# A cross-attention and mixture-of-experts layer: second biases added in the tiles and by GpSimd, K's second plane repeated by DMA

## The chip, the cores and the metric

One core of one Trainium2 chip runs the whole layer in one launch. The metric is the device time of a run in microseconds (us), as the median of several runs. Differences under 0.2% can't be told from no change for this kernel.

## What is computed

Eight batch elements, each with 512 query rows of 256 and 1024 context rows of 192; everything is float32.

```
x = x + tanh(g_xattn) * (attention(layernorm(x), ctx) @ Wo + bo)        # 8 heads of 64
xf = layernorm(x)                                                       # 4096 tokens of 256
scores = softmax(xf @ gate_w.T);  w, idx = top_k(scores, 2);  w = w / (sum(w) + 1e-20)
y  = sum over the two chosen experts e:  w_e * (relu(xf @ w1[e].T + b1[e]) @ w2[e].T + b2[e])
y  = y + relu(xf @ ws1.T + bs1) @ ws2.T + bs2                           # the shared expert
x = x + tanh(g_ffn) * y
```

The change is about b2 (one row of 256 for each of 8 experts), bs2 (one row of 256), and about how K is laid out for the scores.

## The kernel before, in words

The program is written per engine, with its order fixed by hand and semaphores between the engines. It has three stages.

**Elements.** A loop (`Fori`, one pass of it an element) takes the batch elements one after the other. An element is four windows, w = 0 to 3, one for each pair of heads; a window has 16 steps, t = 0 to 15, one for each 128 context rows of each of the two heads. A step on TensorE is one score product (`score_step`, L1152 and L1153, two matmuls) and the product of an earlier step with V (`pv_step`). Everything else is put between these steps at fixed places (w, t): the products that make Q and K of the next window (`q_product` at t = 0, `k_product` at t = 2 and 5), the row maxima of the next window (`max_scores`, t = 8 to 15, reduced by VectorE in `row_max`, L738), and the work on the element before: output projection (`out_product`, L1137), second layernorm, routing (`route`, 12 parts), the shared expert (`first_product`, L1221, and `second_product`, L1232 and L1233), and the scattering of its rows to the experts' slots in DRAM by GpSimd (`scatter`, L414).

K lies in `k2[p % 2][e]`, one tensor for each head of a pair, with two planes of 1024 columns. Plane 0 holds the head's 64 rows in rounded form and in the other 64 partitions the rest that the rounding left (`k_low`, L727). Plane 1 holds the same 64 rounded rows again, and one row of -1 that subtracts the row maximum. ScalarE writes both planes of a head with one copy from PSUM, 64 partitions by 1024 elements (`k_out`, L530); two heads and two halves make four copies in a window. SyncE's queue carries the loads, the stores and the moves of the row maxima (`max_to_row`), in the order in which they are written down.

The second bias of all experts is added on TensorE. `route` parts 10 and 11 make a table of weights `comb` (a column for each of 8 experts, and a ninth of ones), `turn_weights` transposes it in four pieces (L1214), ScalarE copies it to `combT` (L581), and `second_product` ends each sum of 256 columns with one more product, `combT` with `b2r`, the nine bias rows (L1233). A float32 product counts as two matmul instructions here. `add_shared` on VectorE (L858) then adds the result times tanh(g_ffn) to `x1`.

**The turn.** After the last element the same steps run for the last group of 512 tokens with nothing beside them: layernorm, routing, shared expert, `slots`, eight scatters (L414), and `tables` on VectorE, which says which tile belongs to which expert. SyncE loads a tile's 128 rows (`load_tile`, L356) only when all scatters have landed.

**Tiles.** 72 tiles of 128 rows, a loop with two tiles in a pass. For tile j TensorE runs, in this order, `tile_first(j + 1)` (L1336), `tile_in(j + 2)` (transposes, L1328), `tile_turn(j)` (L1344) and `tile_second(j - 1)` (L1352). VectorE runs `weigh_tile(j + 1)` (L1028 to L1033), `hidden_tile(j + 1)` (L1023: adds b1 of the tile's expert, whose number is first looked up by `value_load`, L1020) and `result_tile(j - 1)` (L1044: the result times the row's weight). `hid` has one buffer: `hidden_tile(j + 1)` waits for `tile_turn(j)`, and `tile_first(j + 2)` waits for `hidden_tile(j + 1)`, which empties its bank. GpSimd adds each tile's rows to the output with an indirect DMA (L489).

## Time and profile before

| | us |
|---|---|
| median of 3 runs | 1615.13 (1613.94 to 1615.74) |
| the profiled execution, its own time | 1611.54 |
| its span, first to last instruction | 1609.6 |
| start, before the first score step | 0 to 41.5 |
| elements | 41.5 to 1242 |
| the turn | 1242 to 1297.7 |
| tiles | 1297.7 to 1609.6 |

The profiled execution is 0.2% faster than the median of the runs. PE is TensorE's matmuls and PEld its weight loads, DVE is VectorE, ACT ScalarE, POOL GpSimd, SP SyncE; a "q" behind an engine's name is its sequencer. Matmuls are pipelined, and the end of one is modelled, so the distance between the starts of two of them, or of their weight loads, is the better measure of what they cost.

### The profile page before, as it was taken

How to read it: one execution, taken by the hardware profiler on the slowest of the kernel's cores; microseconds unless marked ns; L12 is line 12 of the kernel's file. 1: busy time of each engine (PE TensorE's matmuls, PEld its weight loads, DVE VectorE, ACT ScalarE, POOL GpSimd, SP SyncE). 2: the span in 40 equal slices, each digit the busy share in tenths (PEclk: the TensorE clock that was granted, in tenths of full speed). 3: DMA queues.
4: the chain of work that ended last, by engine and by line, in shares of the span. 5: the costliest groups of instructions: out<-in, count | busy, mean ns of one | idle time of the engine just before them, and what ended most of it. 6: DMA issues, size and time to landing. Idle time of an engine off the chain costs nothing.

```text
span 1609.6 us, 25151 instructions
## 1 busy us (share of the span) xinstructions
PE 1536.8 (95%) x5912; PEld 1083.0 (67%) x5913; DVE 900.5 (56%) x2025; ACT 850.1 (53%) x1510; POOL 610.8 (38%) x556
## 2 busy tenths in 40 slices
PE   4999999999999999999999999999998789999997
PEld 3666776677677667766776677667765557677775
DVE  7567567556755674567466657665652433443433
ACT  3677666556755675666566665656664112222221
POOL 2234333434343335334433533343335324444444
PEclk9999999999999999999999999999999799999999
DMA  4000000100010001000100110010004633333432
GB/s 121 19 9 14 27 14 14 41 27 13 13 40 27 13 13 66 13 0 28 52 13 0 40 40 13 0 40 27 1 1 152 211 83 62 63 63 63 65 61 34
DMA packets 50782, 64.25 MB, mean 40 GB/s; under 512 B 15641, under 2 KB 40354, under 8 KB 50594
## 3 DMA queue, kind: packets, MB, share of 16 engines
q1 hardware_dynamic: 36002, 45.47, 9.3%
q0 software_dynamic: 13440, 16.96, 6.1%
q10 hardware_dynamic: 1280, 1.19, 0.3%
q8 instruction: 17, 0.28, 0.1%
q14 instruction: 43, 0.35, 0.1%
HBM read 40.18 MB, written 24.32 MB: 40 GB/s over the span
## 4 chain that ended last, share of the span: by engine, by line
PE 80%; issue 7%; ACT 6%; DVE 5%; POOL 1%; DMA 0%; ACTq 0%; POOLq 0%; DVEq 0%; SPq 0%
PE psMS L1128 9%; PE bank L1170 9%; PE bank L1336 8%; PE bank L1352 8%; PE bank L1152 6%; PE bank L1153 5%; PE bank L1221 4%; PE bank L1137 4%; PE bank L1090 3%; PE bank L1232 3%; PE bank L1178 3%; PE bank L1175 3%; PE bank L1174 3%; PE bank L1344 2%; ACT probs L563 2%
## 5 line engine op out<-in xcount | busy, mean ns | idle before, releaser
L423 POOL TENSOR_TENSOR p_lo<-probs,p_hi 128x512 fp32r<-128x512 f32 x256 | 334.8, 1309 | 673.7 <-PE bank L1170 463.2
L563 ACT ACTIVATE probs<-bank 128x512 f32<-128x512 f32 x512 | 297.0, 599 | 255.5 <-PE bank L1153 241.1
L738 DVE TENSOR_REDUCE mhalf<-psMS 128x1 f32<-128x512 f32 x512 | 329.2, 685 | 146.9 <-PE psMS L1128 145.1
L1152 PE MATMUL bank<-q,k 128*128 128x512 f32 x512 | 261.5, 511 | 6.3 <-issue 2.7
L1170 PE MATMUL bank<-probs,v 128*128 128x512 f32 x512 | 261.2, 591 | 0.0
L1128 PE MATMUL psMS<-k,q 128*128 128x512 f32 x512 | 217.1, 499 | 5.7 <-DVE mhalf L738 2.6
L1153 PE MATMUL bank<-q,k 128*128 128x512 f32 x512 | 201.7, 394 | 0.0
L1128 PEld LDWEIGHTS psMS<-k,q 128*128 128x128 f32 x512 | 151.7, 309 | 66.8 <-DVE mhalf L738 23.5
L565 ACT ACTIVATE p_hi<-bank 128x512 fp32r<-128x512 f32 x256 | 152.9, 597 | 0.0
L1152 PEld LDWEIGHTS bank<-q,k 128*128 128x128 f32 x512 | 97.2, 190 | 76.0 <-issue 40.1
L530 ACT CAST k<-bank 64x1024 fp32r<-64x1024 f32 x128 | 129.0, 1008 | 34.3 <-PE bank L1106 32.8
L1336 PE MATMUL bank<-w,xsT 128*128 x288 | 137.4, 600 | 2.8 <-DVE hid L1023 1.9
L727 DVE TENSOR_TENSOR k<-bank,k 64x512 fp32r<-64x512 f32 x128 | 88.1, 689 | 90.3 <-ACT k L530 89.3
L1352 PE MATMUL bank<-w,hidT 128*128 x576 | 136.4, 380 | 1.1 <-ACT hidT L653 0.8
L759 DVE RECIPROCAL rden<-denp 128x128 f32<-128x128 f32 x128 | 115.2, 929 | 23.9 <-ACT denp L557 22.9
L489 POOL DMA_INDIRECT out<-ys,home_i x72 | 112.1, 1558 | 40.8 <-issue 39.2
L1153 PEld LDWEIGHTS bank<-q,k 128*128 128x128 f32 x512 | 96.6, 189 | 40.1 <-issue 28.7
L653 ACT ACTIVATE hidT<-bank 128x512 f32<-128x512 f32 x72 | 43.0, 597 | 134.3 <-PE bank L1352 134.3
L1352 PEld LDWEIGHTS bank<-w,hidT 128*128 128x128 f32 x576 | 103.8, 190 | 12.8 <-issue 1.7
L1170 PEld LDWEIGHTS bank<-probs,v 128*128 128x128 f32 x512 | 96.2, 188 | 22.3 <-issue 0.2
L1023 DVE TENSOR_TENSOR hid<-bank,b1r 128x512 f32<-128x512 f32 x72 | 49.8, 692 | 108.5 <-PE bank L1344 103.6
L1178 PE MATMUL bank<-p_lo,v_hi 128*128 128x512 f32 x256 | 102.1, 399 | 0.6 <-POOL p_lo L423 0.6
(187 smaller groups left out, 2246.9 us busy)
## 6 DMA issues: line engine op xcount, KB each, us to landing
xs<-slots_dram SPq DMA_DIRECT2D x72, 130.5 KB, 2.1
ctx_raw<-in_ctxT SPq DMA_DIRECT2D x8, 512.0 KB, 3.5
xin<-in_x SPq DMA_DIRECT2D x8, 512.0 KB, 4.0
x<-in_x SPq DMA_DIRECT2D x8, 512.0 KB, 3.3
out<-x SPq DMA_DIRECT2D x8, 512.0 KB, 2.7
w<-in_w1T SPq DMA_DIRECT2D x8, 512.0 KB, 7.9
w<-in_w2T SPq DMA_DIRECT2D x8, 512.0 KB, 9.9
ctx_raw<-in_ctxT SPq DMA_DIRECT2D x14, 256.0 KB, 3.8
```

The lines of the kernel that those rows point to most:

```text
L423: nc.gpsimd.tensor_tensor(p_lo[:, s % 2, :], probs[:, s % NP, :], p_hi[:, s % NP, :].bitcast(F32), ALU.subtract).then_inc(p_lo_ok, 1)
L530: nc.scalar.copy(k2[p % 2][e][rows, :, cols], ps[rows, :].unsqueeze(1) .broadcast_to([DH, 2, 512])).then_inc(k_sb, 1)
L563: nc.scalar.activation(probs[:, s % NP, :], psS[s % 2][:], ACT.Exp, scale=SCALE).then_inc(exp_done, 1)
L565: nc.scalar.activation(p_hi[:, s % NP, :], psS[s % 2][:], ACT.Exp, scale=SCALE).then_inc(p_hi_ok, 1)
L738: nc.vector.reduce_max(mhalf[:, h % 2, half, t:t + 1], psMS[:, 512 * half:512 * half + 512], AX.X).then_inc(mx_done, 1)
L1128: nc.tensor.matmul(psMS[:, cols], q2[p % 2][e][:, 0, t::TT], k2[p % 2][e][:, 0, cols], start=True, stop=True).then_inc(ms_full, 1)
L1152: nc.tensor.matmul(psS[s % 2][:], k[:, 0, cols], q[:, 0, :], start=True, stop=False)
L1153: nc.tensor.matmul(psS[s % 2][:], k[:, 1, cols], q[:, 1, :], start=False, stop=True).then_inc(s_full, 1)
L1170: nc.tensor.matmul(psO[0][:], beside_ones(v), probs[:, s % NP, :], start=(c == 0), stop=(c == CC - 1)).then_inc(pv_done, 1)
L1178: nc.tensor.matmul(psO[1][:], beside_ones(v_hi), p_lo[:, s % 2, :], start=False, stop=(c == CC - 1)).then_inc(pv_done, 1)
L1336: last = nc.tensor.matmul(psH[:], xsT[:, c, :], w1[:, bass.ds(e, 1), c, :].rearrange("p a f -> p (a f)"), start=(c == 0), stop=(c == DCH - 1))
L1352: last = nc.tensor.matmul(psY[:, 0:D], hidT[:, f, :], w2[:, bass.ds(e, 1), f, :].rearrange("p a d -> p (a d)"), start=(f == 0), stop=(f == ...
```

## The change

- The nine bias rows no longer go through TensorE: `turn_weights`, `weights_turned`, `comb`, `combT`, `pick` and L1233 go, and the two instructions in `route` that made the table.
- The shared bias is multiplied by tanh(g_ffn) once, at the start (`tgbs`), and GpSimd adds it to `x1` in every element but the first at (w, t) = (2, 2), long after the second layernorm has read `x1` (`add_bias`, an instruction of 128 partitions by 1024 elements); for the last group after its eight scatters. `add_shared` waits for it.
- b2 of all experts is broadcast to 128 partitions once (1 MB, after the last output projection). VectorE gets one more instruction for each tile, `bias_tile`: the row's weight times the bias of the tile's expert, 128 by 256, with a lookup of the expert's number. `result_tile` then multiplies and adds in one instruction instead of multiplying.
- `k_out` copies a head's 64 rows to plane 0 alone (64 by 512), and SyncE repeats them in plane 1 with a DMA from SBUF to SBUF, four of 128 KB in a window. `score_step` waits for them at the start of each head. In SyncE's order they stand behind the loads of w = 0 and ahead of `store_x1`, of the loads of the next context and of `max_to_row`.

```diff
             sp.dma_start(bs1c[:], bs1).then_inc(late_in, 16)
-            sp.dma_start(b2r[0:E, :], b2).then_inc(late_in, 16)
-            sp.dma_start(b2r[E:E + 1, :], bs2.rearrange("(a d) -> a d", a=1)).then_inc(late_in, 16)
+            sp.dma_start(tgbs[:], bs2.partition_broadcast(P)).then_inc(late_in, 16)
...
+            def repeat_k(b, p, half):
+
+                cols = slice(512 * half, 512 * half + 512)
+                for e in range(2):
+                    rows = slice(DH * e, DH * e + DH)
+                    sp.wait_ge(k_sb, 2 * ((b * PAIRS + p) * KH + half) + e + 1)
+                    sp.dma_start(k2[p % 2][e][rows, 1, cols].bitcast(F32), k2[p % 2][e][rows, 0, cols].bitcast(F32)
+                                 ).then_inc(k_again, 16)
...
                     if w == 0 and not last:
                         load_x(b + 1)
+                    if ahead:
+                        for half in range(KH):
+                            repeat_k(nb, np_, half)
                     if w == PAIRS - 1 and not first:
                         store_x1(b - 1)
...
+            sp.wait_ge(out_full, 2 * BATCH)
+            sp.dma_start(b2r[:], b2.rearrange("e d -> (e d)").partition_broadcast(P)
+                         .rearrange("p (e d) -> p e d", d=D)).then_inc(w_late_in, 16)
...
+            def add_bias(g):
+                pool.wait_ge(tgbs_ok, 1)
+                pool.wait_ge(b_xn, g * TT + TT)
+                nc.gpsimd.tensor_tensor(x1[:], x1[:], tgbs[:, :].unsqueeze(1).broadcast_to([P, TT, D]), ALU.add
+                                        ).then_inc(xbias_ok, 1)
...
+                        if (w, t) == B_BIAS and not first:
+                            add_bias(b - 1)
...
             for k in range(2 * TT):
                 scatter(GROUPS - 1, k)
+            add_bias(GROUPS - 1)
...
                 for e in range(2):
                     rows = slice(DH * e, DH * e + DH)
-                    nc.scalar.copy(k2[p % 2][e][rows, :, cols], ps[rows, :].unsqueeze(1)
-                                   .broadcast_to([DH, 2, 512])).then_inc(k_sb, 1)
+                    nc.scalar.copy(k2[p % 2][e][rows, 0, cols], ps[rows, :]).then_inc(k_sb, 1)
...
-            def weights_turned(g):
-                act.wait_ge(cT_full, g + 1)
-                nc.scalar.copy(combT[:], psW[JOB["cT", 0]][0:E + 1, :]).then_inc(cT_sb, 1)
...
-                    nc.vector.tensor_tensor(pick[:], chosen[:], over_last(wn[:].rearrange(by_choice), E), ALU.mult
-                                            ).then_inc(g_step, 1)
...
-                    dve.wait_ge(g_step, k + 15)
-                    nc.vector.tensor_tensor(comb[:, :, 0:E], pick[:, 0, :, :], pick[:, 1, :, :], ALU.add
-                                            ).then_inc(comb_ok, 1)
...
                 dve.wait_ge(f2_full, 2 * g + j + 1)
+                dve.wait_ge(xbias_ok, g + 1)
...
+            def bias_tile(j, i):
+                e = dve.value_load(tile_e_i[0:1, bass.ds(j, 1)], min_val=0, max_val=E - 1)
+                dve.wait_ge(w_sum, j + 1)
+                need(dve, c_y, j - 1)
+                nc.vector.tensor_scalar(bias[i][:], b2r[:, bass.ds(e, 1), :].rearrange("p a d -> p (a d)"),
+                                        weight[:, bass.ds(j, 1)], None, ALU.mult).then_inc(c_bias, 1)
...
-                dve.wait_ge(w_sum, j + 1)
-                nc.vector.tensor_scalar(ys[i][:], psY[:, 0:D], weight[:, bass.ds(j, 1)], None, ALU.mult).then_inc(c_y, 1)
+                dve.wait_ge(c_bias, j + 1)
+                nc.vector.scalar_tensor_tensor(ys[i][:], psY[:, 0:D], weight[:, bass.ds(j, 1)], bias[i][:], ALU.mult,
+                                               ALU.add).then_inc(c_y, 1)
...
             with dve.Fori(3, TILES - 2, 2) as j:
                 for i in range(2):
                     weigh_tile(dve.snap(j + i + 1), i)
+                    bias_tile(dve.snap(j + i), 1 - i)
                     hidden_tile(dve.snap(j + i + 1))
                     result_tile(dve.snap(j + i - 1), i)
...
                     pe.wait_ge(k_lo_ok, 4 * (b * PAIRS + h // 2) + 4)
+                    pe.wait_ge(k_again, 16 * 4 * (b * PAIRS + h // 2 + 1))
...
-            def turn_weights(g):
-                pe.wait_ge(comb_ok, g + 1)
-                ps = job("cT", 0, cT_sb, g + 1)
-                for t in range(TT):
-                    last_one = nc.tensor.transpose(ps[0:E + 1, t * P:t * P + P], comb[:, t, :], ident[:])
-                last_one.then_inc(cT_full, 1)
...
-                pe.wait_ge(cT_sb, g + 1)
...
                     for f in range(FC):
-                        nc.tensor.matmul(ps[:, i * D:i * D + D], hT[:, f, mine], ws2[:, f, :], start=(f == 0), stop=False)
-                    last_one = nc.tensor.matmul(ps[:, i * D:i * D + D], combT[:, mine], b2r[:], start=False, stop=True)
+                        last_one = nc.tensor.matmul(ps[:, i * D:i * D + D], hT[:, f, mine], ws2[:, f, :],
+                                                    start=(f == 0), stop=(f == FC - 1))
...
-B_CT, B_RANK, B_SLOTS = (2, 11), (2, 14), ((2, 15), (3, 0), (3, 1), (3, 2))
+B_BIAS, B_RANK, B_SLOTS = (2, 2), (2, 14), ((2, 15), (3, 0), (3, 1), (3, 2))
```

## Rows read from the trace of the kernel before

**Rows 1.** The page: busy time of the engines, share of the span, instructions.
```profile
PE 1536.8 (95%) x5912; PEld 1083.0 (67%) x5913; DVE 900.5 (56%) x2025; ACT 850.1 (53%) x1510; POOL 610.8 (38%) x556
```

**Rows 2.** Instructions by line: busy us, mean ns | idle before, who ended it.
```profile
L530 ACT CAST k<-bank 64x1024 fp32r<-64x1024 f32 x128 | 129.0, 1008 | 34.3 <-PE bank L1106 32.8
...
L540 ACT CAST q<-bank 64x512 fp32r<-64x512 f32 x64 | 37.2, 581 | 1.6
...
L1233 PE MATMUL bank<-b2r,combT 9*128 9x256 f32 x64 | 22.2, 426 | 0.0
...
L401 POOL TENSOR_TENSOR x<-x,tgbo 128x1024 f32<-128x1024 f32 x8 | 19.1, 2392 | 13.6 <-DMA x<-in_x 13.6
```

**Rows 3.** Timeline of weight loads around one `second_product`: start, us, idle before.
```profile
761.83 1.48 PEld L1232 LDWEIGHTS bank<-ws,hT 128*128 128x128 f32 x7 [0.24 <-issue]
...
766.93 0.19 PEld L1153 LDWEIGHTS bank<-q,k 128*128 128x128 f32 x1
```

**Rows 4.** The same around one `out_product`.
```profile
816.73 3.46 PEld L1137 LDWEIGHTS bank<-wo,oT 128*128 128x128 f32 x16
...
820.43 0.19 PEld L1153 LDWEIGHTS bank<-q,k 128*128 128x128 f32 x1
```

**Rows 5.** The same at one `turn_weights`.
```profile
736.25 0.56 PEld L1214 LDWEIGHTS bank<-ident,comb 128*9 128x9 f32 x4
```

**Rows 6.** Waits over the whole run: us in total, times, longest.
```profile
PEld bank L1152 <- ACT probs L563: 27.5, 36, 0.9
...
PEld bank L1221 <- DVE k L727: 6.3, 6, 1.0
```

**Rows 7.** Timeline of TensorE at the first K copies of window 1.
```profile
837.40 1.02 PE L1170 MATMUL bank<-probs,v 128*128 128x512 f32 x2
...
838.49 0.39 PE L1153 MATMUL bank<-q,k 128*128 128x512 f32 x1
838.73 1.02 PE L1170 MATMUL bank<-probs,v 128*128 128x512 f32 x2
...
840.18 0.39 PE L1153 MATMUL bank<-q,k 128*128 128x512 f32 x1
```

**Rows 8.** Waits of weight loads in one pass of the loop, 700 to 854.8.
```profile
PEld psMS L1128 <- DVE mhalf L738: 3.6, 11, 0.9
```

**Rows 9.** Line L743: ns min/median/max, first and last start.
```profile
L743 DVE TENSOR_TENSOR mcol<-mhalf x64: 161/164/1280, 39.2 to 1209.2; 128x4 fp32r<-128x4 f32 x64
```

**Rows 10.** Timeline at the start of window 2.
```profile
868.48 1.01 POOL L396 TENSOR_TENSOR rstd<-vare,minus_half 128x4 f32<-128x4 f32 x1
...
872.11 1.38 DVE L691 TENSOR_SCALAR xin<-xin,mean,rstd 128x256 f32<-128x256 f32 x4
```

**Rows 11.** Timeline of one tile in the loop of tiles.
```profile
1431.34 0.48 DVE L1044 TENSOR_SCALAR ys<-bank,weight 128x256 f32<-128x256 f32 x1 [0.89 <-PE bank L1352]
...
1432.31 0.16 DVE L1033 TENSOR_TENSOR weight<-picked 128x1 f32 x1
...
1433.37 1.56 POOL L489 DMA_INDIRECT out<-ys,home_i  x1 [0.53 <-issue]
...
1433.81 0.69 DVE L1023 TENSOR_TENSOR hid<-bank,b1r 128x512 f32<-128x512 f32 x1 [1.33 <-PE bank L1344]
...
1434.94 0.41 PEld L1336 LDWEIGHTS bank<-w,xsT 128*128 128x128 f32 x2
```

**Rows 12.** Line L1020, the lookup of a tile's expert in VectorE's queue.
```profile
L1020 DVEq TENSOR_LOAD <-tile_e_i x72: 299/305/1036, 1298.1 to 1592.2; - x72
```

**Rows 13.** Timeline of the turn: scatters beside the tables, then the first tile.
```profile
1287.12 0.98 POOL L414 DMA_INDIRECT slots_dram<-rows,slot_i  x1 [0.31 <-issue]
1287.19 0.19 DVE L1005 TENSOR_SCALAR tile_e<-tile_e 128x72 f32<-128x72 f32 x1
...
1292.21 0.96 POOL L414 DMA_INDIRECT slots_dram<-rows,slot_i  x1 [0.30 <-issue]
...
1297.71 0.28 PEld L1328 LDWEIGHTS bank<-ident,xs 128*128 128x128 f32 x2 [5.59 <-issue]
```

More of the change, by code:

```diff
@@ L189, in flamingo_layer @@
         b1r = sb("b1r", [P, E, FF])
+        b2r = sb("b2r", [P, E, D])
         cnt = sb("cnt", [P, E])
@@ L215, in flamingo_layer @@
         hidT = sb("hidT", [P, FC, P])
+        bias = [sb(f"bias{i}", [P, D]) for i in range(2)]
         ys = [sb(f"ys{i}", [P, D]) for i in range(2)]
@@ L313, in max_to_row @@
                 sp.dma_start(to.rearrange("o (p t) -> o p t", t=TT), mcol[:, h % 2, :].bitcast(F32)).then_inc(m_row[h % 2], 16)
+            def repeat_k(b, p, half):
[5 more added lines that the diff above has]
+                                 ).then_inc(k_again, 16)
             def element(b, first, last):
                 for w in range(PAIRS):
+                    ahead = not (last and w == PAIRS - 1)
+                    nb, np_ = (b, w + 1) if w < PAIRS - 1 else (b + 1, 0)
                     if w == 0 and not first:
@@ L327, in element @@
                     for e in range(2):
-                        if not (last and w == PAIRS - 1):
-                            max_to_row(b if w < PAIRS - 1 else b + 1, 2 * ((w + 1) % PAIRS) + e)
+                        if ahead:
+                            max_to_row(nb, 2 * np_ + e)
+            for half in range(KH):
+                repeat_k(0, 0, half)
             for e in range(2):
@@ L865, in gate_and_counts @@
                 nc.vector.tensor_copy(count[:], count_i[:]).then_inc(tgbo_ok, 1)
+                dve.wait_ge(late_in, 16 * N_LATE)
+                nc.vector.tensor_scalar(tgbs[:], tgbs[:], tg[:, 1:2], None, ALU.mult).then_inc(tgbs_ok, 1)
                 dve.wait_ge(tok_ok, 1)
@@ L950, in _ @@
             element(0, True, False)
-            dve.wait_ge(init, 13)
+            dve.wait_ge(init, 12)
             with dve.Fori(1, BATCH - 1) as b:
@@ L1050, in _ @@
                 hidden_tile(j)
+            for j in range(2):
+                bias_tile(j, j)
             weigh_tile(2, 0)
@@ L1054, in _ @@
             weigh_tile(3, 1)
+            bias_tile(2, 0)
             hidden_tile(3)
@@ L1059, in _ @@
                     weigh_tile(dve.snap(j + i + 1), i)
+                    bias_tile(dve.snap(j + i), 1 - i)
                     hidden_tile(dve.snap(j + i + 1))
                     result_tile(dve.snap(j + i - 1), i)
+            bias_tile(TILES - 1, (TILES - 1) % 2)
             for j in range(TILES - 2, TILES):
@@ L1294, in _ @@
             pe.wait_ge(late_in, 16 * N_LATE)
-            pe.wait_ge(init, 13)
+            pe.wait_ge(init, 12)
             with pe.Fori(1, BATCH - 1) as b:
```

29 lines of the change are left out of this document (10 added, 19 removed).

## The prediction, made before the changed kernel ran

> **What bounds the kernel.** I read the page first, then the groups by line, the waits, and last the timeline of the stretches that the change touches. TensorE is busy 95% of the span, no other engine over 56% [rows 1]. So work taken from ScalarE, VectorE or GpSimd is worth only the waits of TensorE that it ends, while work taken from TensorE among the elements is worth its full distance in the queue. In the tiles the reader should look at the order of one tile: each engine waits for TensorE there, and VectorE has one short slack that the change uses (below).
>
> **TensorE's bias products.** By the group L1233 is 64 instructions and 22.2 us [rows 2], but ends of matmuls are modelled, so I measure distances. One call of `second_product` takes 766.93 - 761.83 = 5.10 us from its second weight load to the load of L1153 behind the next score product [rows 3]. `out_product` is the same 16 instructions of 256 columns without bias products: 820.43 - 816.73 = 3.70 from its first load to that of L1153, and less one load distance (3.46 / 16 = 0.22) 3.48 [rows 4]. The difference, 1.62 us, is what four bias instructions and the restarts behind them cost a call. The loop of elements has seven groups with two calls each: 14 x 1.62 = **22.7 us**. The eighth group lies in the turn, off the path (below). The four transposes cost 0.56 a group [rows 5], 3.9 for seven. They stand at (2, 11), where VectorE reduces row maxima and is nearly full, so I take **3.0**, with 0 and 3.9 as bounds. Nothing else waits on these products: `add_shared` gets its input earlier.
>
> **ScalarE's K copies.** A copy of 64 by 1024 takes 1.01 us, one of 64 by 512 of the same kind (Q) 0.58 [rows 2]. Each half's pair of copies gets 2 x 0.43 = 0.85 shorter, and what stands behind it in ScalarE's queue is the exponential that a score product waits for. 36 waits of weight loads for it sum to 27.5 us [rows 6], but a weight load that waits lies partly beside the matmul before it. In such a case the distance from L1170 to L1153 is 840.18 - 838.73 = 1.45, where the step before has 838.49 - 837.40 = 1.09 [rows 7]: a wait of 0.93 costs 0.36, so 0.57 of each is covered. 27.5 - 36 x 0.57 = 7.0, and since waits under 0.57 cost nothing rather than less than nothing, about **8.0 us**. A copy pair shorter by 0.85 ends all of it. The bound below is 0, if VectorE is late next. That engine's work in the first half of a window hangs on the same copies: L1221 waits 6.3 us in six places for `k_low` [rows 6], by the same cover 6.3 - 6 x 0.57 = **2.9**. In window 1 VectorE works without a gap from `k_low` to the row maxima, and TensorE then waits for these (3.6 us of such waits in a pass, the longest 0.9 [rows 8]). There VectorE starts up to 0.8 earlier; I take 0.36 more for each of seven elements, **2.5**, bounds 0 and 5. At the very start four K copies stand ahead of the Q copies for which TensorE waits: at most 4 x 0.43 = 1.7, of which I take **1.1**, as the second pair also waits for its own product.
>
> **The repeats by DMA.** The copies end at about step 3 and step 6, and the repeats are needed at the next window's step 0, some 10 steps of over 1.5 us later. A transfer of a few us is hidden there, and what SyncE has behind it in w = 1 to 3 (the context's load, `store_x1`, the row maxima) is itself needed at step 8 or later. Cost 0; with the cover gone it would be some us at each of 32 windows.
>
> **GpSimd's shared bias.** The instruction is that of L401: 2.39 us [rows 2]. In window 2 GpSimd comes to it right behind L396, which ends at 869.49, so it would end at about 871.9. VectorE's next instructions from SBUF to SBUF, L691, begin at 872.11 [rows 10]. That matters because such an instruction can be held by GpSimd's: L743 usually takes 0.16, but up to 1.28, when `p_low` runs beside it [rows 9]. Here it just passes: cost 0, at the most 2.4 x 7 = 17. The next work of GpSimd, `p_low` at step 8, is over ten us away. The Trainium skill ("SBUF — State Buffer", section "Who interferes with whom") calls this an exclusive lock for the whole instruction, held by whichever began first; the trace's 1.28 beside 0.16 agrees.
>
> **The turn.** The scatters end at 1292.21 + 0.96 = 1293.17 and the first tile's transposes start at 1297.71 [rows 13]. Between them lie the last scatter's landing and the load of the tile. `add_bias` behind the scatters ends at about 1295.6, and two `add_shared` of some 0.75 after it at 1297.1, just ahead of 1297.7. Cost 0, above it at most 2. That the second products of the last group get shorter gains nothing, since the scatters set the end. The load of 1 MB of b2 starts when the last output projection is done, 40 us before its use.
>
> **The tiles.** The new multiply-and-add from PSUM should lie between L1044's 0.48 and L1023's 0.69, and TensorE needs it only after three more groups of its own: 0. `bias_tile` is harder. `hidden_tile` starts at 1433.81, when `tile_turn` lets it, and ends at 1434.50; the weights of the next first product load at 1434.94 [rows 11]. So it may be 0.4 late. Between L1033 at 1432.31 and it there is now a lookup of 0.30 [rows 12] and its register steps, together about 0.8 as I estimate from the gap of 1.5 that the queue has. With `bias_tile` there are two lookups and an instruction of 0.35 (a fourth of L691's 1.38 [rows 10]) that runs beside the second. `hidden_tile` could start at 1432.31 + 1.7 = 1434.0, 0.2 later than now: covered, or in the later one of every two tiles short by up to 0.1. I take **-1.5 us** over 36 pairs. Bounds: 0, and 0.2 on each of 72 tiles, -14, if the second lookup waits for the bias instruction to end.
>
> **Sum.** 22.7 + 3.0 + 8.0 + 2.9 + 2.5 + 1.1 - 1.5 = 38.7 us. The profiled execution's 1611.5 becomes 1572.8. The median of the runs is 3.6 above the profiled one, so 1615.1 becomes **1576.4 us**, for which I say 1576.5. The likeliest case's own range is 1569 to 1584.
>
> **Rivals.**
> - *VectorE late in the tiles* (chance 0.15). The second lookup or a slower bias instruction takes `hidden_tile` past its 0.4 us, and TensorE waits in each tile. For: the slack is the smallest in the kernel. Against: VectorE is idle 1.33 us ahead of `hidden_tile` [rows 11]. It costs up to 14 more: about 1587, 1590 at the worst.
> - *VectorE takes the elements' gain back* (0.12). TensorE arrives earlier and waits longer for row maxima, or the shared bias holds L691. For: the 3.6 us of waits in a pass [rows 8] and a margin of 0.2 [rows 10]. Against: in windows 0 and 3 no such wait is long. Of 8.0 + 2.9 + 2.5 + 3.0 some 12 go: about 1588.
> - *More than the sum* (0.08). The V products and window 1 also gain from the shorter copies, the tiles lose nothing: about 1567.
> - *GpSimd and VectorE block each other in the tiles: slower* (0.04). `bias_tile` is an instruction from SBUF to SBUF with one input, and GpSimd issues an indirect DMA of 1.56 us in each tile [rows 11]. It would start at 1432.31 + 0.85 = 1433.2, the DMA at 1433.37. If it came behind and were held to the DMA's end, 1434.93, `hidden_tile` would end at about 1436.4 and the first product be 1.5 late: 72 x 1.5 = 108, minus 40 gained, 1683. It decides from 40 / 72 = 0.55 us a tile. Against: L1005, of the same kind, took 0.19 beside an indirect DMA's issue [rows 13], and `bias_tile` would come first. The same section of the Trainium skill has descriptor writing by GpSimd locked out while such a VectorE instruction runs; L1005's row shows no wait on VectorE's side, and on GpSimd's side a delay of 0.35 a tile would be covered.
>
> The forecast has 0.61. A difference within 0.2% (3.2 us) is no change for this kernel; to end there nine tenths of the sum would have to be lost at once. **Faster 0.94, same 0.02, slower 0.04.** The range, with the bounds of tiles and windows, is **1566 to 1590**.
>
> **What would show it.** Right: `second_product` 3.5 us from its second load, no waits of 0.9 of L1152 for ScalarE, K copies of 0.58, a loop pass shorter by 3.2 + 0.5 + 1.2 + 0.4 + 0.4 = 5.6 us, tiles at 4.10 us each or within 0.05, the first tile's transposes as far behind the last scatter as now (4.5 us). Wrong: a wait of L1336 for `hid` in the tiles, L691 held in window 2, longer waits for `mhalf`, a wait of L1152 for the repeats, or of the first tile for `add_shared`.

## The result, and the profile after

| | before | after |
|---|---|---|
| median of four runs, us | 1614.54 (1612.91 to 1615.74) | 1569.97 (1568.77 to 1574.86) |
| profiled execution: time / span, us | 1611.54 / 1609.6 | 1574.86 / 1573.1 |
| granted clock of the profiled execution | 0.990 | 0.983 |

The ratio is 0.973, 95% interval 0.9707 to 0.9754: 44.6 us less, where 38.7 were forecast. The two profiled executions differ by only 36.7 us, because the one of before is faster than the four runs of its kernel here and the one of after is the slowest of its own. So the profile of after is read here for its steps, and a second profile of it (experiment 5) for its total.

The page after, with the columns of [rows 1]. TensorE lost 35 us of busy time and is still the bound; ScalarE lost 56, VectorE gained 24.

```profile
PE 1502.1 (95%) x5816; PEld 1078.0 (69%) x5817; DVE 924.4 (59%) x2082; ACT 794.0 (50%) x1502; POOL 629.1 (40%) x563
```

Instructions by line, as [rows 2]. L556 is the K copy (L530 before), L1066 the result of a tile with the bias (L1044 before), L1045 the new multiply of a tile's bias, L1038 `hid`'s add (L1023 before).

```profile
L556 ACT CAST k<-bank 64x512 fp32r<-64x512 f32 x128 | 74.1, 579 | 48.3 <-PE bank L1134 46.7
...
L1038 DVE TENSOR_TENSOR hid<-bank,b1r 128x512 f32<-128x512 f32 x72 | 49.8, 691 | 48.5 <-PE bank L1362 42.9 <-PE bank L1354 5.0 <-issue 0.6
...
L1066 DVE SCALAR_TENSOR_TENSOR ys<-bank,weight,bias 128x256 f32<-128x256 f32 x72 | 34.8, 484 | 48.9 <-PE bank L1370 48.9
...
L1045 DVE TENSOR_SCALAR bias<-b2r,weight 128x256 f32 x72 | 26.8, 372 | 53.9 <-DVE weight L1055 51.4 <-issue 1.8 <-DVE ys L1066 0.5
```

The K copy takes 0.58 us as forecast, the new multiply 0.37, and the multiply-and-add out of PSUM as much as the plain multiply before it. The line of `hid`'s add puts 42.9 us of idle time down to TensorE, 70 times some 0.6; most of it is not a wait for TensorE, as the timeline of a tile below and experiment 8 show. The next fence has the weight loads around one `second_product`, as [rows 3]: from its second load to that of the second score product (L1182) it is 745.65 - 742.19 = 3.46 us, where it was 5.10.

```profile
742.19 3.21 PEld L1253 LDWEIGHTS bank<-ws,hT 128*128 128x128 f32 x15 [0.24 <-issue]
745.43 0.19 PEld L1181 LDWEIGHTS bank<-q,k 128*128 128x128 f32 x1
745.65 0.19 PEld L1182 LDWEIGHTS bank<-q,k 128*128 128x128 f32 x1
```

Waits over the whole run, as [rows 6] and [rows 8]. The score product's waits for the exponential fell from 27.5 us to 9.2. A weight load waits for the row maxima 0.5 us at the most, where 0.9 was the longest. The waits for K's low part (`k_low`) did not all go: at L1221 (now L1243) they fell from 6.3 us to 1.8, but at the K product two steps ahead of it (L1130) they rose from 1.8 to 4.0.

```profile
PEld psMS L1156 <- DVE mhalf L755: 20.8, 70, 0.5
...
PEld bank L1181 <- ACT probs L588: 9.2, 29, 0.9
...
PEld bank L1130 <- DVE k L744: 4.0, 6, 0.7
```

Start of window 2, as [rows 10]. GpSimd's add of the shared bias (L425) ends at 848.08 and VectorE's next instructions from SBUF to SBUF (L708) begin at 848.32: it just passes, as forecast. In none of the seven elements of this profile does an instruction of VectorE from SBUF to SBUF fall into the add. L735 beside the add, with one input from PSUM, takes its usual 0.68.

```profile
844.70 1.01 POOL L414 TENSOR_TENSOR rstd<-vare,minus_half 128x4 f32<-128x4 f32 x1
845.68 2.40 POOL L425 TENSOR_TENSOR x<-x,tgbs 128x1024 f32<-128x1024 f32 x1
846.37 0.68 DVE L735 TENSOR_TENSOR q<-bank,q 64x512 fp32r<-64x512 f32 x1 [2.78 <-ACT q L565]
...
848.32 1.38 DVE L708 TENSOR_SCALAR xin<-xin,mean,rstd 128x256 f32<-128x256 f32 x4
```

One tile, as [rows 11]. Before, `tile_turn` stood just ahead of `hid`'s add at 1433.81:

```profile
1432.98 0.60 PE L1344 MATMUL bank<-ident,hid 128*128 128x128 f32 x4
```

There the add starts 0.2 us behind its end, and so it does in every tile before. After, `tile_turn` (L1362) ends at 1470.74 and the add starts 0.51 behind it; from tile to tile the distance is 0.51 and 0.31 in turn, so the add comes 0.3 and 0.1 us later. It ends at 1471.94, 0.25 ahead of the load that needs it, and a pair of tiles takes 8.20 us as before.

```profile
1468.40 0.48 DVE L1066 SCALAR_TENSOR_TENSOR ys<-bank,weight,bias 128x256 f32<-128x256 f32 x1 [0.69 <-PE bank L1370]
...
1469.37 0.16 DVE L1055 TENSOR_TENSOR weight<-picked 128x1 f32 x1
...
1470.14 0.60 PE L1362 MATMUL bank<-ident,hid 128*128 128x128 f32 x4
...
1470.35 0.41 DVE L1045 TENSOR_SCALAR bias<-b2r,weight 128x256 f32 x1 [0.82 <-DVE weight L1055]
1470.43 1.56 POOL L515 DMA_INDIRECT out<-ys,home_i  x1 [0.53 <-issue]
...
1471.25 0.69 DVE L1038 TENSOR_TENSOR hid<-bank,b1r 128x512 f32<-128x512 f32 x1 [0.50 <-PE bank L1362]
...
1472.19 0.31 PEld L1354 LDWEIGHTS bank<-w,xsT 128*128 128x128 f32 x2
```

The turn, as [rows 13]: the last scatter ends at 1253.89 and the first tile's transposes start 4.62 us later (4.54 before); the two `add_shared` end at 1257.79, 0.7 ahead of them.

```profile
1252.93 0.96 POOL L438 DMA_INDIRECT slots_dram<-rows,slot_i  x1 [0.30 <-issue]
1253.90 2.36 POOL L425 TENSOR_TENSOR x<-x,tgbs 128x1024 f32<-128x1024 f32 x1
...
1256.38 1.41 DVE L871 SCALAR_TENSOR_TENSOR x<-bank,tg,x 128x512 f32<-128x512 f32 x2 [6.78 <-POOL x L425]
...
1258.51 0.29 PEld L1346 LDWEIGHTS bank<-ident,xs 128*128 128x128 f32 x2 [10.11 <-issue]
```

### The profile page after: what moved, and what is told of

Same layout as the page of the kernel before. It is cut to its first block, busy times and chain, and to the rows that moved or that the text cites. A ratio compares the mean times of both kernels' runs of the same rounds, so it can differ in the third digit from the quotient of the medians.

```text
span 1573.1 us, 25651 instructions
## 1 busy us (share of the span) xinstructions
PE 1502.1 (95%) x5816; PEld 1078.0 (69%) x5817; DVE 924.4 (59%) x2082; ACT 794.0 (50%) x1502; POOL 629.1 (40%) x563
## 3 DMA queue, kind: packets, MB, share of 16 engines
q1 hardware_dynamic: 46512, 63.43, 14.5%
## 4 chain that ended last, share of the span: by engine, by line
PE 92%; issue 2%; DVE 2%; ACT 2%; POOL 1%; DMA 0%; POOLq 0%; ACTq 0%; SPq 0%; DVEq 0%
PE bank L1199 14%; PE psMS L1156 9%; PE bank L1354 8%; PE bank L1370 8%; PE bank L1181 7%; PE bank L1182 7%; PE bank L1165 4%; PE bank L1243 4%; PE bank L1118 4%; PE bank L1207 3%; PE bank L1204 3%; PE bank L1203 3%; PE bank L1253 3%; PE bank L1362 2%; PE bank L1130 1%
## 5 line engine op out<-in xcount | busy, mean ns | idle before, releaser
L588 ACT ACTIVATE probs<-bank 128x512 f32<-128x512 f32 x512 | 300.3, 599 | 246.9 <-PE bank L1182 231.5
L1181 PE MATMUL bank<-q,k 128*128 128x512 f32 x512 | 272.9, 533 | 3.9 <-issue 2.7
L1182 PE MATMUL bank<-q,k 128*128 128x512 f32 x512 | 201.8, 394 | 0.0
L1182 PEld LDWEIGHTS bank<-q,k 128*128 128x128 f32 x512 | 97.0, 189 | 48.9 <-issue 36.9
L1203 PE MATMUL bank<-p_hi,v_hi 128*128 128x512 f32 x256 | 101.0, 395 | 0.0
L1204 PE MATMUL bank<-p_hi,v_lo 128*128 128x512 f32 x256 | 101.0, 394 | 0.0
```

The costliest lines, as they stand in the source:

```text
L588: nc.scalar.activation(probs[:, s % NP, :], psS[s % 2][:], ACT.Exp, scale=SCALE).then_inc(exp_done, 1)
L1181: nc.tensor.matmul(psS[s % 2][:], k[:, 0, cols], q[:, 0, :], start=True, stop=False)
L1182: nc.tensor.matmul(psS[s % 2][:], k[:, 1, cols], q[:, 1, :], start=False, stop=True).then_inc(s_full, 1)
L1203: nc.tensor.matmul(psO[1][:], beside_ones(v_hi), p_hi[:, s % NP, :], start=(c == 0), stop=False)
```

## The experiments

Twelve kernels ran in three sets of four, each set with its own runs of the kernel before (medians 1613.64, 1612.37 and 1614.04 us); the ratios of a set are to its own. Experiments 1 to 4 are one set; 5 and 7 to 9 the second; 6 and 10 to 12 the third. Of each edit the lines that carry it are shown. The table cuts each profiled span at four starts on TensorE: the first output projection (end of the first element's attention), the last one, the first tile's transposes, the first tile's second product. "Elements" is from the first output projection to the last: six passes of the loop and the last element.

| kernel | to first projection | elements | turn | first tile | rest of tiles | median, us | ratio to before (95%) |
|---|---|---|---|---|---|---|---|
| before | 197.25 | 1050.95 | 49.51 | 12.58 | 299.3 | 1614.54 | |
| before again | 197.95 | 1050.82 | 49.62 | 12.32 | 299.3 | 1614.10 | 1.0002 (0.9992, 1.0012) |
| after | 196.39 | 1012.41 | 49.71 | 14.88 | 299.7 | 1569.97 | 0.9730 (0.9707, 0.9754) |
| after again | 193.37 | 1012.11 | 48.50 | 11.93 | 299.7 | 1569.09 | 0.9727 (0.9714, 0.9741) |
| biases alone | 199.04 | 1025.77 | 48.91 | 12.31 | 299.7 | 1587.89 | 0.9842 (0.9829, 0.9856) |
| repeat alone | 194.50 | 1036.39 | 48.46 | 14.71 | 299.6 | 1594.31 | 0.9877 (0.9861, 0.9892) |
| no bias products | 199.77 | 1027.87 | 48.87 | 12.61 | 299.3 | 1589.85 | 0.9853 (0.9839, 0.9866) |
| shared bias in window 1 | 193.69 | 1017.48 | 49.08 | 12.40 | 299.8 | 1574.23 | 0.9761 (0.9748, 0.9775) |
| no tile bias | 194.83 | 1011.55 | 48.82 | 11.92 | 299.4 | 1568.21 | 0.9721 (0.9707, 0.9735) |
| tile bias twice | 194.32 | 1011.48 | 49.18 | 12.28 | 327.8 | 1597.00 | 0.9903 (0.9889, 0.9917) |
| no repeats | 193.54 | 1011.45 | 49.10 | 12.02 | 300.0 | 1569.99 | 0.9736 (0.9722, 0.9749) |
| slots first | 194.97 | 1002.64 | 49.82 | 12.27 | 299.9 | 1560.53 | 0.9668 (0.9655, 0.9681) |
| rank early | 193.70 | 1012.12 | 45.59 | 14.73 | 299.7 | 1567.10 | 0.9706 (0.9693, 0.9719) |
| both | 194.33 | 1002.79 | 45.49 | 14.59 | 299.8 | 1557.83 | 0.9648 (0.9635, 0.9661) |

**1. Biases alone.** From the changed kernel:

```diff
-  nc.scalar.copy(k2[p % 2][e][rows, 0, cols], ps[rows, :]).then_inc(k_sb, 1)
+  nc.scalar.copy(k2[p % 2][e][rows, :, cols], ps[rows, :].unsqueeze(1)
+                 .broadcast_to([DH, 2, 512])).then_inc(k_sb, 1)
...
-  repeat_k(nb, np_, half)
...
-  pe.wait_ge(k_again, 16 * 4 * (b * PAIRS + h // 2 + 1))
```

> The biases as in the changed kernel, K's second plane written by ScalarE as before (no repeats by DMA). Theory (the gain is the sum of two independent parts): 22.7 us of bias products + 3.0 of transposes - 1.5 in the tiles = 24 us less than before, 1590 us; the pass of the loop of elements shorter by 3.2 + 0.4 = 3.6 us, second_product 3.5 us from its second load to the next score product's, and TensorE's waits for the exponentials still about 36 of together 27 us. Rival (the parts take the same time away, since a shorter queue of TensorE lengthens its waits for ScalarE): under 18 us less, and the waits for the exponentials grow above 32 us.

Measured: 25.8 us less than before. The elements are 25.2 shorter, a pass of the loop 3.6 (154.80 to 151.22 in the mean of six), and the waits for the exponential stay as in [rows 6]. The theory holds; the rival is out.

```profile
PEld bank L1176 <- ACT probs L584: 27.1, 35, 0.9
```

**2. The repeat alone.** From the kernel before:

```diff
-  nc.scalar.copy(k2[p % 2][e][rows, :, cols], ps[rows, :].unsqueeze(1)
-                 .broadcast_to([DH, 2, 512])).then_inc(k_sb, 1)
+  nc.scalar.copy(k2[p % 2][e][rows, 0, cols], ps[rows, :]).then_inc(k_sb, 1)
...
+  repeat_k(nb, np_, half)
...
+  pe.wait_ge(k_again, 16 * 4 * (b * PAIRS + h // 2 + 1))
```

> The repeat of K's second plane by DMA alone; bias products, table and transposes as before. Theory: 8.0 (exponentials behind shorter K copies) + 2.9 (waits for k_low) + 2.5 (window 1) + 1.1 (start) = 14.5 us less than before, 1600 us; pass shorter by 2.0 us; waits for the exponentials from 27 us to about 10. Rival (the waits of weight loads are covered by the matmuls before them nearly whole, or VectorE is late next): 0 to 5 us less, the waits for exponentials gone and those for VectorE's row maxima (mhalf) longer. Together with the biases alone the two should give the 44.6 us that the whole change gained if they add up; a sum under 39 would say that they help each other, or that something outside both (the clock at the start and behind the turn) gave the rest.

Measured: 19.3 us less than before, above the theory's 14.5 and far from the rival's 5. The elements give 14.6 of it, the stretch ahead of the first output projection 2.8. The two profiles are only 15.9 apart, since the first tile takes 2.1 longer here (at a granted clock of 0.63, experiment 5). The waits for the exponential are down to 8.6 us:

```profile
PEld bank L1169 <- ACT probs L579: 8.6, 30, 0.8
```

25.8 and 19.3 make 45.1, against 44.6 and 43.3 for the two measurements of the whole: the parts add up. In the elements alone 25.2 + 14.6 = 39.8 stand against 38.5 and 38.8 in the two profiles of after, and 39.4 to 39.5 in the three of experiments 7 to 9, whose elements hold the same products. So what both parts take away is hardly more than these profiles differ among themselves.

**3. Before without its bias products** (the second biases are left out of the result):

```diff
-  nc.tensor.matmul(ps[:, i * D:i * D + D], hT[:, f, mine], ws2[:, f, :], start=(f == 0), stop=False)
-  last_one = nc.tensor.matmul(ps[:, i * D:i * D + D], combT[:, mine], b2r[:], start=False, stop=True)
+  last_one = nc.tensor.matmul(ps[:, i * D:i * D + D], hT[:, f, mine], ws2[:, f, :],
+                              start=(f == 0), stop=(f == FC - 1))
```

> The kernel before without its 64 bias products (the second biases are left out of the result); table, transposes and wide K copies stay. Theory: 14 calls x 1.62 us = 22.7 us less than before, 1592 us, second_product 3.5 us. Rival (a bias product costs no more than its 0.35 us of busy time by line, 56 x 0.35 = 19.5, or less, because TensorE waits behind it anyway): 15 to 19.5 us less. The difference to the kernel with all of the biases moved is the price of the four transposes a group (3.0 us by the theory, 0 to 3.9) less what the tiles lose (1.5).

Measured: 23.8 us less by the medians, 23.1 in the elements, where 22.7 were forecast. The distance of a whole `second_product` is the price, not the busy time of the bias instructions. The kernel with all of the biases moved has elements 1027.87 - 1025.77 = 2.1 shorter still; that is the transposes, together with the table's two instructions on VectorE and the copy on ScalarE that go with them, and with whatever the shared bias on GpSimd costs already taken off.

**4. The shared bias in window 1.** From the changed kernel:

```diff
-  B_BIAS, B_RANK, B_SLOTS = (2, 2), (2, 14), ((2, 15), (3, 0), (3, 1), (3, 2))
+  B_BIAS, B_RANK, B_SLOTS = (1, 2), (2, 14), ((2, 15), (3, 0), (3, 1), (3, 2))
```

> The changed kernel with GpSimd's add of the shared bias moved from window 2, step 2 to window 1, step 2, beside VectorE's work without a gap there. Theory (an instruction of VectorE from SBUF to SBUF is held while GpSimd's add runs, and VectorE is what TensorE waits for in window 1): slower than the changed kernel by 0.5 to 2.4 us in each of six or seven elements, 3 to 17 us, with instructions of VectorE from SBUF to SBUF of up to 2.4 us in window 1. Rival (no such hold, or VectorE's instructions there read PSUM and are not held): within 2 us of the changed kernel, 1568 to 1572 us.

Measured: 1574.2 against 1569.1 to 1570.0, elements 5.4 us longer than in the second profile of after, 0.9 in each of the six passes; window 1 alone is 1.03 longer. That lies within the theory's 3 to 17. The first fence is the timeline of window 1 in this kernel, the second the same instruction in the changed kernel:

```profile
668.13 2.39 POOL L425 TENSOR_TENSOR x<-x,tgbs 128x1024 f32<-128x1024 f32 x1 [5.49 <-DVE rows L708]
...
669.33 1.20 DVE L694 TENSOR_TENSOR mean<-stats 128x4 f32<-128x4 f32 x1
```

```profile
666.37 0.17 DVE L694 TENSOR_TENSOR mean<-stats 128x4 f32<-128x4 f32 x1
```

The instruction of 0.17 us ends at 670.53, as GpSimd's add ends at 670.52: held for 1.03, and as long in each of the six passes. All of VectorE's work behind it is late by that, and the longest of TensorE's waits for the row maxima in a pass grows from 0.5 to 1.3. The hold is shown, and so is the choice of window 2: there nothing of VectorE's from SBUF to SBUF falls into the add. What is held is narrower than the prediction's "from SBUF to SBUF": L694 reads two inputs from SBUF, while the row statistics of the layernorm (`BATCH_NORM_STATS2`, one input from SBUF) ran beside the same add in their usual 0.41. Whether L708, with one input too, would have been held, no run shows.

**5. The changed kernel again, for a second profile.** No edit.

> The changed kernel once more, for a second profile of it. Open: its first profile gained 36.7 us over the profile before, while the medians gained 44.6. Theory (TensorE's granted clock falls to half for some us at the start and behind the turn, in some executions longer than in others): the elements, from the first output projection to the last, again take 1012.4 us (1050.95 before, -38.5), and the first output projection starts at 193 to 195 us instead of 196.4, the first tile's second product 12.3 to 12.7 us behind the first tile's transposes instead of 14.9; together 1568 to 1571 us. Rival (the change itself lost 2 to 3 us at the start or in front of the tiles): 196.4 and 14.9 us again in a profile with a clock of 0.986 or more.

Measured: 1569.09, a span of 1565.6 with a clock of 0.988. The elements agree within 0.3 us; the start and the first tile do not. Busy time and granted clock by stretches, for the first profile of after (the number behind the five engines is the granted clock, PEclk):

```profile
40.00:50.00 10.00, 7.47 (x18) 4.47 (x17) 5.00 (x8) 4.00 (x7) 0.00 (x0) 0.71 0.00 0
50.00:60.00 10.00, 10.00 (x30) 6.79 (x30) 4.39 (x14) 3.72 (x8) 0.00 (x0) 0.78 0.01 2
...
1258.51:1273.39 14.88, 12.12 (x27) 5.77 (x28) 3.23 (x13) 1.84 (x5) 0.00 (x0) 0.63 0.18 62
```

And for the second:

```profile
40.00:50.00 10.00, 7.36 (x20) 4.42 (x19) 5.24 (x8) 3.90 (x7) 0.00 (x0) 0.85 0.00 0
50.00:60.00 10.00, 10.00 (x38) 6.77 (x37) 5.95 (x16) 6.19 (x13) 0.00 (x0) 1.00 0.28 80
...
1253.98:1265.91 11.93, 9.33 (x28) 4.60 (x29) 3.23 (x13) 1.85 (x5) 0.00 (x0) 0.82 0.23 78
```

The same work takes 2.95 us longer in the first tile at 0.63 than at 0.82, and 3.0 us are lost ahead of the first projection. All fourteen profiles agree on the first tile: 14.6 to 14.9 us in the four where the granted clock of that stretch is 0.63, 12.3 to 12.6 in the seven with 0.78 or 0.79, 11.9 to 12.0 in the three with 0.82. The first group holds a kernel without the tiles' bias (repeat alone), the second the kernel before, so it is not the change that decides. TensorE was at the lower of its two levels (1.2 and 2.4 GHz) for longer there, behind 10.11 us in which it loaded no weights (the turn's rows above). The theory holds, with a first tile 0.4 us under its range; the rival is out.

**6. The kernel before again.** No edit.

> The kernel before once more, for a second profile of it. Open: the first output projection starts at 197.25 us in the first profile of before and at 193.4 to 194.8 in four of the six profiles that have the narrow K copies; the forecast has 1.1 us for the start and 1.0 for the first element. Theory (the start gained by the change, since the Q copies for which the first score products wait stand behind four K copies): 197 us again, within 1 us. Rival (the start varies with the granted clock in either kernel): 194 to 196 us in a profile with a full clock there. The elements, from the first output projection to the last, take 1051 us again within 0.5.

Measured: the ratio of the kernel to itself is 1.0002 (0.9992 to 1.0012), the first projection starts at 197.95. The four profiles with wide K copies have it at 197.3 to 199.8, the ten with narrow ones at 193.4 to 196.4. So what comes ahead of the first projection is a gain of the change, found in every kernel with narrow copies and in none with wide ones; it is about 3.9 us between the profiles with the fullest clock.

**7. No bias in the tiles** (the experts' second bias is left out of the result):

```diff
-  bias_tile(dve.snap(j + i), 1 - i)
...
-  nc.vector.scalar_tensor_tensor(ys[i][:], psY[:, 0:D], weight[:, bass.ds(j, 1)], bias[i][:], ALU.mult,
-                                 ALU.add).then_inc(c_y, 1)
+  nc.vector.tensor_scalar(ys[i][:], psY[:, 0:D], weight[:, bass.ds(j, 1)], None, ALU.mult).then_inc(c_y, 1)
```

> The changed kernel without the experts' second bias in the tiles (it is left out of the result): VectorE's lookup and multiply of a tile go, and the result is scaled alone as before. Theory (VectorE has the time before TensorE lets it turn hid; both profiles have 299.3 to 299.7 us from the first tile's second product to the end): 0 to 0.5 us less in the tiles, the same time as the changed kernel within 1 us. Rival, the forecast's term: 1.5 us less; and the forecast's second rival, VectorE late in each tile: 5 to 14 us less.

Measured: 1568.2 against 1569.1 of after again, 299.4 us in the tiles against 299.7. The bias costs 0.3 us over all 72 tiles, not 1.5, and not 14.

**8. The tile's bias twice.**

```diff
+  twice = [sb(f"twice{i}", [P, D]) for i in range(2)]
...
+  for again in range(2):
+      e = dve.value_load(tile_e_i[0:1, bass.ds(j, 1)], min_val=0, max_val=E - 1)
...
-  nc.vector.tensor_scalar(bias[i][:], b2r[:, bass.ds(e, 1), :].rearrange("p a d -> p (a d)"),
+      nc.vector.tensor_scalar((twice, bias)[again][i][:], b2r[:, bass.ds(e, 1), :].rearrange("p a d -> p (a d)"),
```

> The changed kernel with the tile's lookup and bias multiply done twice, the second time into a buffer of its own. It measures VectorE's slack in a tile. Theory, by the changed kernel's rows: between the end of the bias (1470.76) and the start of hid's add (1471.25) VectorE waits 0.5 us for TensorE, and hid ends 0.25 us before the weights that need it load; a second lookup and multiply take about 0.98 us, so hid ends about 0.25 us late in each of 72 tiles: 18 us slower than the changed kernel (10 to 30). Rival (the lookups overlap with other work, or the slack is larger): within 2 us of it. Rival (no slack at all, which would make the bias of the change itself a cost that something else repaid): 0.98 x 72 = 70 us slower.

Measured: 1597.0, 27.9 us slower than after again, all of it in the tiles: 28.1 / 72 = 0.39 a tile. That is inside the theory's range and above its 18. The timeline of this kernel's tiles:

```profile
1467.18 0.69 DVE L1039 TENSOR_TENSOR hid<-bank,b1r 128x512 f32<-128x512 f32 x1 [0.51 <-issue]
...
1469.75 0.35 DVE L1047 TENSOR_SCALAR twice<-b2r,weight 128x256 f32 x1 [0.69 <-DVE weight L1057]
...
1470.59 0.35 DVE L1047 TENSOR_SCALAR bias<-b2r,weight 128x256 f32 x1 [0.49 <-issue]
...
1471.50 0.69 DVE L1039 TENSOR_TENSOR hid<-bank,b1r 128x512 f32<-128x512 f32 x1 [0.55 <-issue]
...
1472.43 0.30 PEld L1356 LDWEIGHTS bank<-w,xsT 128*128 128x128 f32 x2 [0.35 <-issue]
...
1476.19 0.69 DVE L1039 TENSOR_TENSOR hid<-bank,b1r 128x512 f32<-128x512 f32 x1 [0.50 <-issue]
```

A lookup and its multiply take 0.84 (1469.75 to 1470.59), `hid`'s add no longer waits for TensorE but only for its own lookup, and two tiles take 1476.19 - 1467.18 = 9.01, 4.5 each instead of 4.1. TensorE now waits for VectorE's `hid`. So the slack that the change used was enough for one lookup and multiply and not for two: 0.84 - 0.39 = 0.45 us of it were left in a tile. That is less than the 0.75 which the theory read from the rows of after, 0.50 ahead of `hid`'s add and 0.25 behind it, and neither of the two was slack. The 0.50 stand ahead of the add here too, as 0.50 to 0.55 of "issue": they are the add's own lookup. And the load comes 0.24 behind the end of `hid` here as well (1471.50 + 0.69 = 1472.19, then 1472.43), where it waits for it. So the theory's range held, but by luck: its reading of the slack was wrong.

**9. No repeats** (the second plane of K stays empty, so the products with Q's low parts are missing from the scores):

```diff
-  repeat_k(nb, np_, half)
...
-  pe.wait_ge(k_again, 16 * 4 * (b * PAIRS + h // 2 + 1))
```

> The changed kernel without its 128 transfers that repeat K's second plane, and without TensorE's wait for them (the second plane of K is then not written, and the scores lack its half). Theory (each transfer ends some ten steps before its use, and nothing in SyncE's queue behind it is late): the same time as the changed kernel within 1 us, a pass of 149.2 to 149.4 us. Rival (16 transfers a pass hold up the row maxima, the context's loads or the scatters in the same queue or engines): faster by 0.1 us or more a pass.

Measured: 1570.0 against 1569.1. A pass takes 149.10 in the mean of six, 0.11 less than in the second profile of after, which would just meet the rival; but it takes the same with the bias taken twice (149.11), and that kernel has the repeats: no gain. The transfers are hidden.

**10 to 12. What stands next in the path.** Inside the passes after still has one wait of more than a microsecond on TensorE: the first K product of window 3 waits for VectorE to read the ranks out of the bank that both use (second profile of after, whole run):

```profile
PE bank L1130 <- DVE run L855: 7.5, 6, 1.3
```

Slots first, rank early, and both:

```diff
-  if (w, t) in B_SLOTS:
+  if (w, t) == B_SLOTS[0]:
+      slots(b - 1, 0)
+      slots(b - 1, 1)
+  if (w, t) in B_SLOTS[2:]:
       slots(b - 1, B_SLOTS.index((w, t)))
```

```diff
-  for f in range(FC):
+  for f in range(2):
       first_product(last_group, f)
   rank_product(last_group)
+  for f in range(2, FC):
+      first_product(last_group, f)
```

> The changed kernel with VectorE's first two steps of the slots in one place (window 2, step 15), so that the bank of the ranks is read out one step earlier. Theory: TensorE's one wait of 1.3 us a pass, at the first K product of window 3 for the instruction that reads the ranks' last column out of the shared bank, goes: 1.0 to 1.3 us in each of seven elements, 7 to 9 us less than the changed kernel, 1560 to 1562 us. Rival (VectorE is late there next, with K's low part or the row maxima behind the two steps): 0 to 3 us less, and the wait returns at another product of the window.

> The changed kernel with the rank product of the last group, in the turn, ahead of the last two of four first products of the shared expert. Theory (the turn's path is gate, first products, ranks, slots, scatters, load of the first tile): the ranks come 8.39 / 2 = 4.2 us earlier and the first tile with them, 3 to 4.2 us less than the changed kernel, 1565 us. Rival (the mask of the choice, or the shared expert's sums, end last instead): 0 to 1 us.

> The changed kernel with both: the slots' first two steps together, and the rank product of the last group ahead of two first products. Theory: the sum of the two, 10 to 13 us less than the changed kernel, 1556 to 1559 us. Rival: under 7 us less.

Measured: the slots give 8.6 us against after again, of another set; a pass is 147.63 in the mean of six, 1.58 less and so somewhat more than the wait, and that wait is gone from the list. It stood in six passes and not in seven elements, as its line says: the last element is unchanged. The early rank shortens the turn, which is 48.5 to 49.8 us in the other kernels, to 45.6, as expected, but the first tile takes 14.7 us in both kernels that have it, as in the first profile of after:

```profile
1242.61:1257.20 14.59, 12.13 (x27) 5.77 (x28) 3.24 (x13) 1.84 (x5) 0.00 (x0) 0.63 0.19 63
```

(kernel with both, granted clock 0.63). So of some 3.5 us about 2.5 are lost again in these two profiles; by the medians it is 2.0 less than after again, of another set, and 2.7 between "both" and "slots first" of one set. Both lie between the theory's 3 to 4.2 and the rival's 0 to 1. The clock of 0.63 stands in both profiles with the early rank and in two of the twelve others; whether it falls there because of the shorter turn or by chance, so few don't tell. Both together are the fastest kernel here: 1557.8 us, ratio to before 0.9648, 11 us below the changed kernel, as its theory has it.

## Why the prediction was right, and where its sizes were off

The direction was right, and so was the mechanism in the main: TensorE lost its bias products, and its waits behind the wide K copies. 1576.5 was forecast and 1570.0 measured. The step that was off is ScalarE's term in the first element, which has no price of its own in the sum: an even share of the 8.0 is 1.0 us, and 3.1 were measured. Besides, the tiles were priced too dear, and the V products' wait was left out. The sum of 38.7 stands against 44.0 between the two profiles with the fullest clock, before and after again (spans 1609.6 and 1565.6), and against 43.3 and 44.6 between medians.

- **Bias products, 22.7.** Measured 23.1 by leaving them out alone. Taking the distance of a whole `second_product` was right; the 22.2 us of busy time of their line, less one eighth in the turn, would have given 19.4, and 56 load distances of 0.22 us 12.
- **Transposes, 3.0.** Measured 2.1, inside the bounds of 0 and 3.9, with the table's other instructions in it. That VectorE hides the rest is argued and not shown.
- **ScalarE's K copies, 8.0 + 2.9 + 2.5 + 1.1 = 14.5.** This is the term that was too small. Alone the narrow copies gave 14.6 in the elements, where 2.9, 2.5 and seven eighths of 8.0 make 12.4, and the stretch ahead of the first projection gained 3.9 in the changed kernel, where 1.1 and the last eighth make 2.1. The reason for the second shows in the first element. These are score products' weight loads before:

```profile
83.43 0.19 PEld L1152 LDWEIGHTS bank<-q,k 128*128 128x128 f32 x1 [0.24 <-issue]
85.44 0.19 PEld L1152 LDWEIGHTS bank<-q,k 128*128 128x128 f32 x1 [0.93 <-ACT probs L563]
...
88.92 0.19 PEld L1152 LDWEIGHTS bank<-q,k 128*128 128x128 f32 x1 [0.24 <-issue]
91.00 0.19 PEld L1152 LDWEIGHTS bank<-q,k 128*128 128x128 f32 x1 [1.00 <-issue]
```

and in the second profile of after:

```profile
82.67 0.19 PEld L1181 LDWEIGHTS bank<-q,k 128*128 128x128 f32 x1 [0.24 <-issue]
84.00 0.19 PEld L1181 LDWEIGHTS bank<-q,k 128*128 128x128 f32 x1 [0.24 <-ACT probs L588]
...
87.81 0.19 PEld L1181 LDWEIGHTS bank<-q,k 128*128 128x128 f32 x1 [0.24 <-issue]
89.13 0.19 PEld L1181 LDWEIGHTS bank<-q,k 128*128 128x128 f32 x1 [0.24 <-issue]
```

  The step with the wait of 0.93 shrank from 2.01 to 1.33, by 0.68; 0.33 of that comes back in the step behind it (2.36 before, 2.69 after), so 0.35 are left, just what the cover of 0.57 leaves of 0.93. What was missed is the second pair's wait: 1.00 in each of three windows, it stands in the list under "issue", so the 27.5 us of waits for the exponential did not hold it. That step shrank from 2.08 to 1.32, and with the two behind it 0.75 stay a window, 2.2 in three. From the fifth score product (53.30 before, 52.54 after again) to the first projection 3.1 us went (143.95 to 140.83), with 1.0 forecast. The start up to there gave 0.8, forecast 1.1: the first score product comes 2.4 earlier (41.52 to 39.10), more than the bound of 1.7, but the second follows it 1.65 later. One wait for the exponential as long as 0.9 is left over the whole run, where the forecast had none.

  In the passes the three terms came out: by the distances of score products, the mean of six passes of "repeat alone" is 1.03 shorter at step 4 and 5 of windows 1 to 3 (the exponential, an eighth of 8.0), 0.48 at step 7 of window 2 (`k_low`, 0.48) and 0.38 at steps 7 to 9 of window 1 (the row maxima, 0.36). But a term was missing. In window 0 a V product's weights wait for VectorE's low part of V, which hangs on ScalarE's queue behind the K copies as well; before:

```profile
801.36 0.19 PEld L1152 LDWEIGHTS bank<-q,k 128*128 128x128 f32 x1 [0.24 <-issue]
803.25 0.19 PEld L1113 LDWEIGHTS bank<-wv_hi,ctx_hi 128*128 128x128 f32 x1 [0.82 <-DVE v_lo L749]
...
805.46 0.19 PEld L1152 LDWEIGHTS bank<-q,k 128*128 128x128 f32 x1
```

  and with the repeat alone:

```profile
790.24 0.19 PEld L1169 LDWEIGHTS bank<-q,k 128*128 128x128 f32 x1 [0.24 <-issue]
791.56 0.19 PEld L1129 LDWEIGHTS bank<-wv_hi,ctx_hi 128*128 128x128 f32 x1 [0.24 <-issue]
...
794.07 0.19 PEld L1169 LDWEIGHTS bank<-q,k 128*128 128x128 f32 x1
```

  That step went from 4.10 to 3.83: 0.27 here, 0.24 in the mean of six passes, 1.5 in all, most of the 2.2 that the elements gave above the forecast.
- **Repeats 0 and shared bias 0.** The first is shown by taking the transfers away. For the second the move shows that the place decides, and the rows that nothing is held in window 2; no kernel ran without the add. The lock that the prediction cites from the Trainium skill ("SBUF — State Buffer", section "Who interferes with whom") is what the move ran into. The trace agrees: 0.17 us became 1.20, to the end of the add.
- **Turn, 0.** The distance from the scatters to the first tile kept (4.62 against 4.54). After again spent 1.7 less from the last projection to the first tile's second product than before, after 2.5 more; over all kernels but the two with the early rank this stretch lies between 60.4 and 64.6, those with and without the change mixed, so neither is put down to it.
- **Tiles, -1.5.** Too dear: `hid`'s add did move later, by 0.3 and 0.1 in turn where 0.2 were forecast, but that was covered, as a pair of tiles still takes 8.20; over all the tiles 0.3 to 0.4 were lost. The rival that VectorE would be late there, 14 us, is out. Its mechanism exists and starts one lookup further on: with two multiplies it costs 28.
- **The pass.** A pass is 5.6 us shorter (154.80 to 149.21), the very number of the forecast, but partly by luck: its own terms, 3.2 + 0.5 + 1.2 + 0.4 + 0.4, add up to 5.7, the transposes gave 0.3 and not 0.4, and the V products' 0.24 were not in it.
- **The other rivals.** VectorE took back nothing: the longest wait of a weight load for its row maxima fell to 0.5. More than the sum (1567) came true by half: the V products gained and the tiles lost nearly nothing, as it says; the first element's copies, the largest part, it does not name. The costly hold between GpSimd and VectorE in the tiles did not come: the multiply takes 0.41 beside the indirect DMA's issue, 0.42 at the most, against 0.35 otherwise, and that issue takes 1.56 as before.

Of the 5.3 us between 38.7 and 44.0, the first element is 2.1, the seven others 0.7, the tiles 1.1, the turn and first tile 1.7 (not the change's, as far as can be told), less 0.3 at the start.

## What to carry to other kernels

Price a removed product by the distance of the whole group with and without it: 22.7 us were forecast so and 23.1 measured. When a wait is to be ended, price it stage by stage, and look at the waits listed as "issue" and at those one engine further on too: a wait of a full microsecond hid in the one, the V products in the other, and the stage with the least other work (the first element) gave back the most. Before work is given to an engine that is idle on average, look for the place: the same add on GpSimd holds nothing in one window and costs 0.9 us a pass sixteen steps earlier.

## What the runs showed of the hardware

A bias instruction of 9 rows and 256 columns (two make a product) costs 23.1 / 56 = 0.41 us of TensorE's time, with the restarts around it, nearly twice the 0.22 of a full 128-row one. A VectorE instruction of 4 elements a partition, with two inputs in SBUF, was held 1.03 us to the very end of GpSimd's add, while one with an input from PSUM was not (0.68 beside the add as elsewhere), nor was one with a single input from SBUF (0.41). And the two profiles of after differ mostly where TensorE's granted clock differs: of 7.5 us, 3.0 lie ahead of the first projection (0.78 against 1.00 at 50 us) and 2.95 in the first tile (0.63 against 0.82), with 1.2 in the turn and elements equal within 0.3 of 1012.
